# A recommender tower on one core: tiles laid out three fills later, their turns in pairs

### What is the reference?

```python
e = jnp.stack([tbl_f[ids[:, f]] for f in range(39)], axis=1)      # 2048 x 39 x 16
Xi, res = e, []
for W in (W0, W1):                       # W0: 39*39 x 128, W1: 39*128 x 128
    z = jnp.einsum('bmd,bnd->bdmn', e, Xi).reshape(2048, 16, -1)
    Xi = jnp.einsum('bdp,po->bod', z, W)
    res.append(Xi)
z = jnp.sum(jnp.concatenate(res, axis=1), axis=-1)                # 2048 x 256
h = jnp.concatenate([z, dense_ctx], axis=1)
h = jnp.maximum(h @ W_top1 + b_top1, 0.0)
h = jnp.maximum(h @ W_top2 + b_top2, 0.0)
y = h @ W_top3
```

### What was edited?

The tile is laid out ahead of fill 21 instead of fill 18. The four turns of x are issued two at a time, ahead of the last two fills of the tile before, where one stood ahead of each of the last four. The order of the banks' entries and VectorE's copies follow. The work itself is the same.

```diff
-LAY_OUT = STEP - FILLS
+LAY_OUT = STEP - FILLS + 3
+TURNS = 2
...
-        def turn_before(s):
+        def turns_before(s):
             t, n = divmod(s, STEP)
-            k = n - (STEP - TX)
-            return (t + 1, k) if k >= 0 and t + 1 < TILES else None
+            k = TURNS * (n - (STEP - TX // TURNS))
+            return [(t + 1, k + a) for a in range(TURNS)] if k >= 0 and t + 1 < TILES else []
...
             t, n = divmod(s, STEP)
-            turned = TX * (t + 1) + (max(0, n - (STEP - TX) + 1) if t + 1 < TILES else 0)
+            turned = TX * (t + 1) + (TURNS * max(0, n - (STEP - TX // TURNS) + 1) if t + 1 < TILES else 0)
             return s + turned
 
         def entry_of_turn(t, k):
-            return k if t == 0 else entry_of_fill(STEP * t - TX + k) - 1
+            return k if t == 0 else entry_of_fill(STEP * t - (TX - k + TURNS - 1) // TURNS) - TURNS + k % TURNS
...
                 if s + AHEAD < ALL:
-                    if turn_before(s + AHEAD):
-                        turn_x(*turn_before(s + AHEAD))
+                    for turn in turns_before(s + AHEAD):
+                        turn_x(*turn)
                     sum_pairs(s + AHEAD)
...
                 if s < ALL:
-                    if turn_before(s):
-                        copy_x2t(*turn_before(s))
+                    for turn in turns_before(s):
+                        copy_x2t(*turn)
                     low_square(s)
```

### Where does the old version spend its time?

How to read it: one execution, slowest core, us unless ns; L and a number is a source line. 1 busy time by engine, 2 the same in 40 slices (tenths; PEclk the granted TensorE clock), 3 DMA queues, 4 the chain that set the end, 5 groups by cost and what they waited for, 6 DMA issues and landing times.

```text
span 892.1 us, 13152 instructions
## 1 busy us (share of the span) xinstructions
PE 783.1 (88%) x4780; PEld 687.4 (77%) x4780; DVE 525.3 (59%) x902; ACT 505.1 (57%) x977; POOL 605.0 (68%) x630
## 2 busy tenths in 40 slices
PE   1029189899999999999999999999999999999997
PEld 0027178788888888888888888888888888888887
DVE  4126175666757566666667565666666575656640
ACT  5027265665657566565657565566657575655640
POOL 6777777777777777777777777777777777750000
PEclk9559599999999999999999999999999999999998
DMA  7321111212111211212121212212121212111000
GB/s 166 96 60 28 50 23 22 66 23 67 23 51 26 63 23 25 63 22 66 23 59 24 57 23 43 45 22 66 22 66 23 54 26 60 22 23 58 16 0 1
DMA packets 65776, 37.82 MB, mean 42 GB/s; under 512 B 49772, under 2 KB 61981, under 8 KB 65664
## 3 DMA queue, kind: packets, MB, share of 16 engines
q1 hardware_dynamic: 45744, 31.83, 13.2%
q0 software_dynamic: 19968, 5.15, 7.4%
HBM read 21.19 MB, written 15.74 MB: 41 GB/s over the span
## 4 chain that ended last, share of the span: by engine, by line
POOL 68%; issue 22%; PE 9%; DMA 0%; DVE 0%; ACT 0%; POOLq 0%
POOL emb L235 68%; PE mps L308 2%; PE zps L267 1%; PE x1ps L279 1%; PE x1ps L280 1%; PE x1ps L281 1%; PE mps L328 1%; PE gps L299 1%; PE gps L301 0%; PE gps L300 0%; PE mps L317 0%; PE mps L318 0%; PE x1ps L286 0%; DMA emb<-tbl_dram,ids_all 0%; PE zps L258 0%
## 5 line engine op out<-in xcount | busy, mean ns | idle before, releaser
L235 POOL DMA_INDIRECT emb<-tbl_dram,ids_all x624 | 604.3, 968 | 192.3 <-issue 189.9
L394 ACT ACTIVATE zh<-zps 128x512 fp32r<-128x512 f32 x384 | 228.5, 595 | 175.9 <-PE zps L267 174.3
L498 DVE TENSOR_TENSOR zl<-zps,zh 128x512 fp32r<-128x512 f32 x384 | 263.1, 685 | 53.6 <-ACT zps L395 53.5
L395 ACT ACTIVATE zps<-zps 128x512 f32<-128x512 f32 x384 | 228.2, 594 | 0.0
L517 DVE COPY gt<-gps 128x320 f32<-128x320 f32 x256 | 125.0, 488 | 156.8 <-PE gps L301 155.1
L267 PE MATMUL zps<-x2t,sel 80*128 80x512 f32 x384 | 173.1, 452 | 15.2 <-DVE x2t L492 13.8
L308 PE MATMUL mps<-gt,w_sb 128*128 128x128 f32 x1248 | 163.6, 278 | 0.6 <-DVE gt L517 0.6
L308 PEld LDWEIGHTS mps<-gt,w_sb 128*128 128x128 f32 x1248 | 158.8, 194 | 5.1 <-DVE gt L517 1.0
L279 PE MATMUL x1ps<-zh,w0h 128*128 128x512 f32 x384 | 153.6, 400 | 0.0
L280 PE MATMUL x1ps<-zh,w0l 128*128 128x512 f32 x384 | 153.3, 399 | 0.0
L281 PE MATMUL x1ps<-zl,w0h 128*128 128x512 f32 x384 | 151.5, 394 | 0.0
(11 more groups left out here) (61 smaller groups left out, 683.6 us busy)
## 6 DMA issues: line engine op xcount, KB each, us to landing
xrows<-x SPq DMA_DIRECT2D x16, 960.0 KB
xdiag<-xrows SPq DMA_DIRECT2D x256, 40.0 KB
emb<-tbl_dram,ids_all POOLq DMA_INDIRECT x624
wt<-w_top_dram SPq DMA_DIRECT2D x2, 512.0 KB, 9.5
gt<-w_first_dram SPq DMA_DIRECT2D x1, 384.0 KB, 3.3
gt<-dense_t_dram SPq DMA_DIRECT2D x3, 128.0 KB, 4.2
gt<-w_second_dram SPq DMA_DIRECT2D x1, 320.0 KB
ids_all<-ids_in_dram SPq DMA_DIRECT2D x1, 292.5 KB, 3.8
```

Of the source, the lines that this page charges most:

```text
L235: pool.indirect_dma_start(emb[u][:, f, :], None, tables[f], bass.IndirectOffsetOnAxis(ap=ids_all[:, t, f:f + 1], axis=0)).then_inc(emb_in[ ...
L394: act.activation(zh[:, s % ZRING, :], src, ACT.Square).then_inc(zh_made, 1)
L395: act.activation(src, src, ACT.Square).then_inc(zf_made, 1)
L498: dve.tensor_tensor(zl[:, s % ZRING, :], src, zh[:, s % ZRING, :], ALU.subtract).then_inc(zl_made, 1)
```

### What were the times without the change?

| what | value |
|---|---|
| median of 3 runs | 891.94 us (891.11 to 893.77) |
| the profiled execution's own time | 893.93 us |
| its span | 892.1 us |
| busy: TensorE, its weight loads | 783.1 us (88%), 687.4 us (77%) |
| busy: VectorE, ScalarE, GpSimd | 525.3 (59%), 505.1 (57%), 605.0 us (68%) |
| chain that ended last | GpSimd 68%, issue 22%, TensorE 9% |
| mean granted TensorE clock | 0.956 |
| ScalarE's casts of a tile's embeddings (`lay_out`) | first at 55.9 us, last at 799.2 us |

### Did it help?

Run time went up by 2.1%.

The changed kernel takes 909.93 us (median of 4 runs, 908.87 to 912.32) against 891.53 us for the kernel before beside it: a ratio of 1.0209, 95% interval 1.0178 to 1.024. It is slower by 2.1%, where 887.0 us was forecast. Its profiled execution took 908.87 us with a span of 906.1 us; that of the kernel before, 893.93 and 892.1. The spans differ by 14.0 us and the medians by 18.4, and what follows explains the spans.

What follows compares the result with a forecast made beforehand. GpSimd's gathers were taken to set the pace, followed by TensorE's tail after the last gather; 4.3 + 1.0 - 0.4 = 4.9 us off gave 887.0 us, range 885.0 to 890.0.

Steps and rivals of the forecast that it cites:

- TensorE's slack: Steady stretch: TensorE waits 10.7 us in all for laid-out tiles, so about 0.8 us a tile is spare.
- the wait saved in the tiles before the last: Tiles before the end: the saved internal wait only adds slack against the gathers; the saving is taken once, at the end.
- The rival: Last fill needs the preceding fill's bank, two turns between; over 2 us per tile makes about 897 us; slower: chance 0.05.
- The saving at the end: After the last tile arrives: 4.3 + 1.0 - 0.4 = 4.9 us off, taken once.
- the work of two slots done beforehand: Last handover: TensorE does slots 18 and 19 before tile 15 arrives, 2.59 and 1.71 us; 4.3 us off the tail.
- two waits that go: Fills at the turns: the second fill's 0.7 us wait and the first fill's late start both go, 1.0 us.
- The wait for a copied turn: Second fill after TensorE's wait for the new tile: 0.7 us, 9.7 us in 13 tiles, expected to go.
- New waits in the pairs: Turns issued two at a time: some 0.4 us of new waits, taken off the saving.
- The wait for a laid-out tile: Steady stretch: TensorE waits for a laid-out tile in 10 of 14 tiles, 10.7 us in all.

### Why was the prediction wrong?

The forecast was 887.0 us, 0.5% faster; the kernel became 2.1% slower.

**What set the time, and where it was lost.** The forecast had the gathers set the pace, with about 0.8 us of a tile as TensorE's slack, and took the time as the arrival of the last tile's embeddings plus what TensorE has to do then. That held for the kernel before (a tile per 49.5 us) and not for the changed one, where the last tile is taken up 23 us after its embeddings are there. The main cause is a loop that the new place closes. The program goes in slots, one per fill, and every engine has its own order of work. Before each tile's turns (its transposes on TensorE), in slot 20, TensorE waits 2.36 us for the tile to be laid out. VectorE's part of that is queued in slot 21 behind a copy of the sums for layer 2 that TensorE itself made one slot earlier, in slot 19. 13 of 13 tiles show it, and the tile takes 50.75 us, 1.2 more than the gathers need. By the last tile ScalarE's cast is at 819.8 us in place of 799.2. Three runs show the cause. With the layout put ahead of that copy in VectorE's slot, and nothing else changed, the kernel took 892.11 us; with ScalarE's part also put ahead of its copy of layer 2's sum, 883.01 us; laid out one slot earlier, 888.15 us. The changed kernel took 909.93 us, and the kernel before 893.64 beside these three.

The Trainium skill, "PSUM — Partial Sum Buffer", section "Engine vs sequencer instructions", states that the queues of ScalarE, VectorE and GpSimd are strict FIFO. The trace agrees: at 411.17 us VectorE's copy ran after 1.47 us of idling, though the embeddings it was to lay out next had arrived: ScalarE had been casting them since 409.73 us, without a wait for their gathers.

**The step that failed.** "The change moves the place at which TensorE waits for the new tile from slot 18 to slot 20 (ScalarE's from 18 to 21)." The forecast noted that one moved by two and the other by three, and drew nothing from it: "The turns and everything else stay", and the wait saved in the tiles before the last "only adds slack". So the wait for the laid-out tile in every tile was put at nothing new, and it measured 2.36 us in place of 0.8. The distance between TensorE's wait and the layout is what matters: TensorE stands at slot 20, and what VectorE and ScalarE must finish before they lay out the tile in slot 21 includes work of TensorE's slots 19 and 18. Laid out one slot earlier, with all else as in the change, the kernel took 888.15 us, and TensorE waited for the laid-out tile once in 13 handovers.

**The rival.** The strongest way to a slower kernel was seen as the bank of the fill just before, with a cost over some 2 us a tile, beyond the slack and waits of 1.5 us, to make TensorE the limit. That a wait of this size turns a saving into a loss is borne out: with 1.5 us a tile before its turns the kernel took 892.11 us, with 2.36 us 909.93. The wait came from elsewhere, though. The turns in pairs with the old place of the layout took 891.11 us and waited 11.1 us in all for a bank from 150 to 800 us, 0.85 a tile, 8.9 of them at fills and 2.2 at turns; in the changed kernel's handovers the waits inside the pairs are up to 0.3 us.

**What was right.** The saving at the end exists. From the last tile's first turn to the end of the span the kernel before has 892.1 - 802.1 = 90.0 us, the changed one 906.1 - 823.5 = 82.6 us, 7.4 less. Part of it is the clock: the kernel before was granted 0.75 and 0.91 between 865 and 885 us, which is 3.4 us of full clock lost, and the changed one 1.00 to its end.

```profile
865.00:875.00 10.00, 7.68 (x40) 6.50 (x40) 3.59 (x7) 1.22 (x4) 0.00 (x0) 0.75 0.01 2
875.00:885.00 10.00, 9.64 (x78) 9.46 (x77) 0.00 (x0) 0.27 (x1) 0.00 (x0) 0.91 0.00 0
```

The 4.0 left stand against the forecast's 4.9 in all: 4.3 for the work of two slots done beforehand, 1.0 for two waits that go, less 0.4 for new ones. The kernel laid out one slot earlier has 887.3 - 800.8 = 86.5 us with the same fall of the clock as before, 3.5 less than before. So the saving was there, and 0.9 to 1.4 us smaller than forecast. The wait for a copied turn, 9.7 us in 13 tiles, went as forecast. New waits in the pairs were put at 0.4 us and measured 0.8 in the kernel laid out one slot earlier (0.26 and 0.52). Two smaller readings were off. The wait for a laid-out tile was said to be in 10 of 14 tiles; the stretch from 150 to 800 us holds 13 of TensorE's handovers, and the 0.8 us a tile stands. And the last tile does not arrive "near 797 us whatever the other engines do": the last gather began at 796.0 us in the changed kernel, but between 791.2 and 801.0 in the four experiments.

**The sum of the change.** In the profiled executions the last tile's first turn starts 21.4 us later (823.5 and not 802.1) and the part from there on is 7.4 us shorter, together 14.0 us of span. Of the 21.4, 15.6 are the 1.2 us in each of 13 tiles, and 5.4 the clock's falls: four of them (at 260, 413, 567 and 721 us) of 52.10 - 50.75 = 1.35 us. The other 0.4 were there before the first of these tiles. So the clock is a follower here and not the cause.

### What carries over to other kernels?

When work is moved later in a software pipeline, look at each engine's own queue at the new place: whatever stands ahead of it there, and what the engine that will wait for it has to issue first. If that producer is the waiting engine's own last slot, the wait is the whole chain in every round (here 2.36 us, where the averages showed 0.8 us of slack); a slot of the waiting engine's work between the two hides it. A wait whose releaser is the moved work says nothing yet of what held that work up: read one step further back, to what its engine did just before.

### What did the runs show of the hardware?

**VectorE's work on the embeddings lengthens the gathers beside it.** In the kernel before and in the changed one, the gather under way while VectorE subtracts from the embeddings mostly takes 1.6 to 1.9 us instead of 0.94. In the changed kernel, GpSimd during that subtraction (411.97 to 413.18) and after:

```profile
412.17 1.78 POOL L236 DMA_INDIRECT emb<-tbl_dram,ids_all  x1 [0.30 <-issue]
414.26 0.94 POOL L236 DMA_INDIRECT emb<-tbl_dram,ids_all  x1 [0.30 <-issue]
```

In the kernel before two gathers are lengthened at most handovers, one under the product of 0.5 us and one under the subtraction:

```profile
502.19 0.52 DVE L480 TENSOR_TENSOR rz<-emb 128x192 f32<-128x192 f32 x1 [1.97 <-DMA emb<-tbl_dram,ids_all]
502.32 1.22 POOL L235 DMA_INDIRECT emb<-tbl_dram,ids_all  x1 [0.30 <-issue]
503.52 1.22 DVE L482 TENSOR_TENSOR x<-emb,x 128x624 fp32r<-128x624 f32 x1 [0.81 <-ACT x L385]
503.84 1.68 POOL L235 DMA_INDIRECT emb<-tbl_dram,ids_all  x1 [0.30 <-issue]
```

In the kernel with the layout put first in its slot on both VectorE and ScalarE (883.01 us) the subtraction met the gathers otherwise, and from 200 to 650 us the longest gather of a handover took 1.2 to 1.4 us:

```profile
501.05 1.27 DVE L483 TENSOR_TENSOR x<-emb,x 128x624 fp32r<-128x624 f32 x1
501.80 1.30 POOL L236 DMA_INDIRECT emb<-tbl_dram,ids_all  x1 [0.30 <-issue]
```

There all gathers were busy for 598.2 us in place of 604.3, and the last began at 791.2 us and not at 796.9. Its profiled span is 12.1 us below that of the kernel before: 4.7 us because the last tile's first turn starts earlier (797.4 and not 802.1), and 7.4 from there on, as in the changed kernel, of which 3.4 are the fall of the clock that the kernel before had there and this one had not. So the earlier gathers and the clock account for the 883 us against the 887 that was forecast; they were seen together and not tried apart. The Trainium skill, "GPSIMD Engine Reference", section "Specifications", lists GpSimd's SBUF interface as shared with VectorE, with contention from instructions that have two SBUF inputs. Both instructions of VectorE that stand beside a longer gather here have two, and the trace agrees: 1.78 us beside one, 0.94 without.

**The clock after short waits.** After 2.36 us of standing still TensorE's clock fell for about 3 us at every third handover and not at the two between, though the waits were alike. With waits of 1.5 us no window of 100 us from 250 to 750 us shows a fall. The length of the wait alone does not settle it: in the kernel laid out one slot earlier the clock fell after a wait of 1.82 us at 158 us (0.50 from 160 to 162 us), and with VectorE's part alone moved ahead it did not fall after one of 2.31 us there. Why every third stays open.
